# Split keys and queries kept in DRAM as six slots side by side, and fetched as one transfer

## What was changed

Six slots in DRAM, one transfer for a group.

The DRAM tensors hold, for each of the 256 rows, six slots in place of three parts ahead of the rows. A store writes the six slots in three transfers: for keys slots 0-2 from parts 0-2, slots 3-4 from parts 0-1, slot 5 from part 0; for queries part 0 three times, part 1 twice, part 2 once. A fetch reads a group into 96 rows (number of the head x 6 + slot) in one transfer, or in two of 48 rows for layer 1's keys. The semaphore counts follow.

```diff
+def store_parts(eng, kind, to, src, sem):
+    rows, _, n = src.shape
+    for slot, part, many in RUNS:
+        of = src[:, 0:many, :] if kind == "k" else src[:, part:part + 1, :].to_broadcast([rows, many, n])
+        eng.dma_start(to[:, slot:slot + many, :], of).then_inc(sem, DMA)
...
 prepare_sp, store:
-        sp.dma_start(kn.dram["kready"][x["b"], :, P * x["j"]:P * x["j"] + P, c0:c0 + n].rearrange("a p k -> p a k"),
-                     p.ks[:, x["k"] % p.RING, :, 0:n]).then_inc(kept.sem, DMA)
+        store_parts(sp, "k", kn.dram["kready"][x["b"], P * x["j"]:P * x["j"] + P, :, c0:c0 + n],
+                    p.ks[:, x["k"] % p.RING, :, 0:n], kept.sem)
...
 prepare_act:
-                act.wait_ge(kept.sem, kept.at(k // p.RING))
+                act.wait_ge(kept.sem, kept.at(x["stored"]))
...
 head_sp, a split:
-            sp.dma_start(dst[:, P * u.j:P * u.j + P, c0:c0 + n].rearrange("a p k -> p a k"),
-                         a.split_at[u.f][2][:, :, 0:n]).then_inc(stored[u.f].sem, DMA)
+            store_parts(sp, u.kind, dst[P * u.j:P * u.j + P, :, c0:c0 + n], a.split_at[u.f][2][:, :, 0:n], stored[u.f].sem)
...
 head_sp, a fetch:
-            for s, pq, n in RUNS:
-                for k in range(n):
-                    r0 = HD * (s + k)
-                    for it, to, src, part in (("q", a.qaug, "qparts", pq), ("k", a.kaug, "kparts", k)):
-                        if it in u.what:
-                            sp.dma_start(to[r0:r0 + HD, u.g:u.g + u.k, :, :].rearrange("p g j k -> p (g j) k"),
-                                         w[src][part, h0:h1, :].rearrange("(h d) k -> d h k", d=HD)).then_inc(by.sem, DMA)
-                            n_of(u.by)
+            for it, to, src in (("q", a.qaug, "qparts"), ("k", a.kaug, "kparts")):
+                if it in u.what:
+                    sp.dma_start(to[0:R_MASK, u.g:u.g + u.k, :, :].rearrange("p g j k -> p (g j) k"),
+                                 w[src][h0:h1, :, :].rearrange("(h d) s k -> (d s) h k", d=HD)).then_inc(by.sem, DMA)
+                    n_of(u.by)
...
 head_ready_sp, a fetch (keys of layer 1; queries and layer 2's keys as above):
-                        for t in range(2):
-                            r = r0 + HD // 2 * t
-                            sp.dma_start(a.kaug[r:r + HD // 2, u.g, :, :], piece(keys[u.b, k])[c, t, :, h:h + HG, :]).then_inc(by.sem, DMA)
+                for t in range(2):
+                    sp.dma_start(a.kaug[r * t:r * t + r, u.g, :, :],
+                                 piece(keys[u.b])[c, t, h:h + HG, :, :, :].rearrange("h i s k -> (i s) h k")).then_inc(by.sem, DMA)
...
 build:
-                         ... ("kparts", [3, D, S2], BF16), ("qparts", [3, D, T], BF16), ("kready", [B, 3, D, S2], BF16), ("qready", [B, 3, D, T], BF16)
+                         ... ("kparts", [D, 6, S2], BF16), ("qparts", [D, 6, T], BF16), ("kready", [B, D, 6, S2], BF16), ("qready", [B, D, 6, T], BF16)
```

More of the change, by code:

```diff
@@ L80, in fence @@
                 eng.wait_ge(sem, value)
+RUNS = ((0, 0, 3), (3, 1, 2), (5, 2, 1))
+def store_parts(eng, kind, to, src, sem):
[3 more added lines that the diff above has]
+        eng.dma_start(to[:, slot:slot + many, :], of).then_inc(sem, DMA)
 def flat2(a):
@@ L175, in __init__ @@
         self.chunks, self.splits, s, k = [], dict(pool=0, dve=0), 0, 0
+        self.stores = [0] * self.RING
         self.swaps = [0] * self.RING
@@ L192, in __init__ @@
                     c["keys"][-1]["swap"] = self.swaps[k % self.RING]
+                    c["keys"][-1]["stored"] = self.stores[k % self.RING]
+                    self.stores[k % self.RING] += len(RUNS) if by else 1
                     s, k = s + 1, k + 1
@@ L360, in prepare_close @@
     for k in range(p.RING):
-        many = len(range(k, p.n_keys, p.RING))
-        kn.sema(f"p_k{k}", DMA).close(many)
+        kn.sema(f"p_k{k}", DMA).close(p.stores[k])
         names.append(f"p_k{k}")
@@ L369, in prepare_close @@
     return [(kn.sema(n).sem, kn.sema(n).base) for n in names]
-RUNS = ((0, 0, 3), (3, 1, 2), (5, 2, 1))
 R_MASK = 16 * 6
@@ L711, in head_dma_counts, with head_stored @@
     return a.dmas[name]
+def head_stored(a, u):
+    before = a.dmas.get(f"stored{u.f}", 0)
+    a.dmas[f"stored{u.f}"] = before + len(RUNS)
+    a.stored_of[u.kind, u.b, u.k, u.j] = (u.f, before, before + len(RUNS))
 def head_sp(kn, a):
@@ L767, in head_sp @@
             sp.wait_ge(split[u.by].sem, split[u.by].at(u.n + 1))
-            sp.dma_start(dst[:, P * u.j:P * u.j + P, c0:c0 + n].rearrange("a p k -> p a k"),
-                         a.split_at[u.f][2][:, :, 0:n]).then_inc(stored[u.f].sem, DMA)
-            a.stored_of[u.kind, u.b, u.k, u.j] = (u.f, n_of(f"stored{u.f}"))
+            store_parts(sp, u.kind, dst[P * u.j:P * u.j + P, :, c0:c0 + n], a.split_at[u.f][2][:, :, 0:n], stored[u.f].sem)
+            head_stored(a, u)
         elif u.kind == "loads":
@@ L817, in head_ready_sp @@
     row = lambda t: t.rearrange("(c p) n -> p c n", p=P)
-    piece = lambda t: t.rearrange("(c t h i) k -> c t i h k", c=DC, t=2, h=H // DC)
+    piece = lambda t: t.rearrange("(c t h i) s k -> c t h i s k", c=DC, t=2, h=H // DC)
     splits = [x for x in plan.units if x.kind in ("q", "k")]
@@ L828, in store @@
             sp.wait_ge(split[x.by].sem, split[x.by].at(x.n + 1))
-            sp.dma_start(to[x.b, :, P * x.j:P * x.j + P, c0:c0 + n].rearrange("a p k -> p a k"),
-                         a.split_at[x.f][2][:, :, 0:n]).then_inc(stored[x.f].sem, DMA)
-            a.stored_of[x.kind, x.b, x.k, x.j] = (x.f, n_of(f"stored{x.f}"))
+            store_parts(sp, x.kind, to[x.b, P * x.j:P * x.j + P, :, c0:c0 + n], a.split_at[x.f][2][:, :, 0:n], stored[x.f].sem)
+            head_stored(a, x)
     def load(x):
@@ L884, in head_ready_sp @@
                 for f in range(2):
-                    last = max(n for (_, b, *_), (at, n) in a.stored_of.items() if b == u.b and at == f)
+                    last = max(n for (_, b, *_), (at, _, n) in a.stored_of.items() if b == u.b and at == f)
                     sp.wait_ge(stored[f].sem, stored[f].at(last))
@@ L890, in head_ready_sp @@
             h0, h1 = HG * HD * u.g, HG * HD * (u.g + u.k)
[L891 to L899, removed]
-                        for t in range(2):
-                            r = r0 + HD // 2 * t
-                            sp.dma_start(a.kaug[r:r + HD // 2, u.g, :, :], piece(keys[u.b, k])[c, t, :, h:h + HG, :]).then_inc(by.sem, DMA)
[L903 to L907, removed]
+            if "q" in u.what:
+                sp.dma_start(a.qaug[0:R_MASK, u.g:u.g + u.k, :, :].rearrange("p g j k -> p (g j) k"),
+                             queries[u.b, h0:h1, :, :].rearrange("(h d) s k -> (d s) h k", d=HD)).then_inc(by.sem, DMA)
+                n_of(u.by)
+            if "k" in u.what and rope:
+                c, h, r = u.g // (NG // DC), HG * (u.g % (NG // DC)), R_MASK // 2
+                for t in range(2):
+                    sp.dma_start(a.kaug[r * t:r * t + r, u.g, :, :],
+                                 piece(keys[u.b])[c, t, h:h + HG, :, :, :].rearrange("h i s k -> (i s) h k")).then_inc(by.sem, DMA)
+                    n_of(u.by)
+            elif "k" in u.what:
+                sp.dma_start(a.kaug[0:R_MASK, u.g:u.g + u.k, :, :].rearrange("p g j k -> p (g j) k"),
+                             keys[u.b, h0:h1, :, :].rearrange("(h d) s k -> (d s) h k", d=HD)).then_inc(by.sem, DMA)
+                n_of(u.by)
             if "k" in u.what:
@@ L957, in head_split @@
         kn.settle(eng, own, eng.tensor_tensor(src, src, a.mask[1][:, u.b:u.b + 1].to_broadcast([P, n]), ALU.mult))
-    before = a.stored_of[u.kind, u.b, u.k, u.j][1] - 1
+    before = a.stored_of[u.kind, u.b, u.k, u.j][1]
     if before:
@@ L2328, in build @@
         kn.dram = {}
-        for n, s, dt in (("xs", [XTILES * P + 2 * N, D], F32), ("ys", [XTILES * P, D], F32), ("kparts", [3, D, S2], BF16),
-                         ("qparts", [3, D, T], BF16), ("maskrow", [B, S2], BF16),
-                         ("keys", [B, D, S2], F32), ("kready", [B, 3, D, S2], BF16), ("qready", [B, 3, D, T], BF16), ("values", [B, P, KT, D], F32)):
+        for n, s, dt in (("xs", [XTILES * P + 2 * N, D], F32), ("ys", [XTILES * P, D], F32), ("kparts", [D, 6, S2], BF16),
+                         ("qparts", [D, 6, T], BF16), ("maskrow", [B, S2], BF16),
+                         ("keys", [B, D, S2], F32), ("kready", [B, D, 6, S2], BF16), ("qready", [B, D, 6, T], BF16), ("values", [B, P, KT, D], F32)):
             kn.dram[n] = nc.dram_tensor(n, s, dt).ap()
```

## What the kernel has to compute

```python
for layer in (0, 1, 2):                       # 16 heads, 16 numbers each
    q = layernorm(x) @ Wq + bq                # layer 1: rotary turn of q and k, and a mask
    k, v = ctx @ Wk + bk, ctx @ Wv + bv
    s = einsum("bhtd,bhcd->bhtc", q, k) * scale
    x = x + tanh(g_x[layer]) * (softmax(s) @ v @ Wo + bo)
    x = x + tanh(g_f[layer]) * ffn[layer](layernorm(x))   # quantised linear, or experts
```

## Baseline

| | before |
|---|---|
| time, median of 3 runs | 4198.43 us (4198.1 to 4203.25) |
| profiled execution, its own time | 4194.82 us |
| its span, granted TensorE clock | 4193.6 us, 0.931 |
| PE busy | 3592.3 us (86%) |
| DVE busy | 2199.6 us (52%) |
| ACT busy | 2082.3 us (50%) |
| DMA | 236788 packets, 383.78 MB, 92 GB/s |
| queue q1 (SyncE's) | 192022 packets, 248.07 MB, 27.6% of 16 engines |

### Profiler output for the unedited kernel

How to read it: one execution, slowest core, us unless ns; L and a number is a source line. 1 busy time by engine, 2 the same in 40 slices (tenths; PEclk the granted TensorE clock), 3 DMA queues, 4 the chain that set the end, 5 groups by cost and what they waited for, 6 DMA issues and landing times.

```text
span 4193.6 us, 54282 instructions
## 1 busy us (share of the span) xinstructions
PE 3592.3 (86%) x19494; PEld 1921.9 (46%) x19494; DVE 2199.6 (52%) x3456; ACT 2082.3 (50%) x4574; POOL 606.6 (14%) x617
## 2 busy tenths in 40 slices
PE   5999999988579999998895899999989788794993
PEld 2334343335223333334793233333259555583993
DVE  6766666727467777763104777777530211342332
ACT  2566666652136666664333366666723322352661
POOL 2111111002142512001202101100010100003013
PEclk8999999999779999998998799999989899996996
DMA  8142424124544423204646523432065500303556
GB/s 148 32 64 47 64 51 64 12 86 148 160 100 66 100 46 60 40 1 148 216 159 155 100 36 56 52 52 33 1 211 203 182 32 32 112 1 127 187 179 99
DMA packets 236788, 383.78 MB, mean 92 GB/s; under 512 B 46203, under 2 KB 163523, under 8 KB 234347
## 3 DMA queue, kind: packets, MB, share of 16 engines
q1 hardware_dynamic: 192022, 248.07, 27.6%
q0 software_dynamic: 27360, 98.58, 7.7%
q10 hardware_dynamic: 17141, 33.66, 2.2%
HBM read 281.09 MB, written 94.68 MB: 90 GB/s over the span
## 4 chain that ended last, share of the span: by engine, by line
PE 68%; DVE 16%; DMA 5%; issue 5%; ACT 3%; POOL 2%; SPq 1%; ACTq 0%; another core or an unknown queue 0%; DVEq 0%; POOLq 0%
PE pv L1194 13%; PE m L1158 10%; DVE mxp L1045 10%; PE s L1180 9%; PE h L2115 8%; PE y L2124 8%; PE s L1132 2%; PE s L1449 2%; PE m L1215 2%; PE y L1466 2%; PE h L273 2%; PE h L281 2%; PE m L1207 1%; PE s L1142 1%; PE m L1201 1%
## 5 line engine op out<-in xcount | busy, mean ns | idle before, releaser
L1045 DVE TENSOR_REDUCE mxp<-m 128x1 f32<-128x802 f32 x1536 | 1446.3, 987 | 518.5 <-PE m L1158 516.5
L1281 ACT ACTIVATE e_t<-s 128x512 f32<-128x512 f32 (+1 forms) x2496 | 1357.1, 599 | 709.7 <-PE s L1180 708.6
L1158 PE MATMUL m<-kaug,qaug 97*128 97x401 bf16 x3072 | 811.2, 347 | 136.3 <-DMA qaug<-qready 56.3
L1180 PE MATMUL s<-qaug,kaug 100*128 100x512 bf16 (+1 forms) x2496 | 862.8, 384 | 24.4 <-ACT e_t L1281 11.8
L1194 PE MATMUL pv<-e_t,v 128*32 128x512 f32 (+1 forms) x4992 | 669.8, 609 | 0.1
L1180 PEld LDWEIGHTS s<-qaug,kaug 100*128 100x128 bf16 (+1 forms) x2496 | 235.4, 101 | 696.2 <-ACT e_t L1281 482.2
L1158 PEld LDWEIGHTS m<-kaug,qaug 97*128 97x128 bf16 x3072 | 274.5, 99 | 538.2 <-DVE mxp L1045 223.7
L2124 PE MATMUL y<-w,hT 128*128 (+1 forms) x1504 | 345.0, 383 | 11.6 <-DVE hT L1963 11.6
L2124 PEld LDWEIGHTS y<-w,hT 128*128 128x128 f32 x1504 | 282.1, 193 | 48.2 <-issue 6.4
L2115 PE MATMUL h<-xtT,w 128*128 128x128 f32 x2496 | 295.8, 277 | 3.2 <-issue 3.1
L2115 PEld LDWEIGHTS h<-xtT,w 128*128 128x128 f32 x2496 | 289.1, 194 | 4.4 <-issue 3.5
(11 more groups left out here) (287 smaller groups left out, 3348.7 us busy)
## 6 DMA issues: line engine op xcount, KB each, us to landing
w<-in_L_w POOLq DMA_DIRECT2D x78, 1024.0 KB, 5.4
w<-in_L_w SPq DMA_DIRECT2D x24, 1024.0 KB, 13.4
kaug<-kparts SPq DMA_DIRECT2D x96, 200.1 KB
kaug<-kready SPq DMA_DIRECT2D x192, 100.1 KB
kaug<-kready SPq DMA_DIRECT2D x96, 200.1 KB
p_ctx<-in_ctxT SPq DMA_DIRECT2D x36, 512.0 KB, 4.6
values<-p_vb ACTq DMA_DIRECT2D x36, 512.0 KB
kready<-p_ks SPq DMA_DIRECT2D x36, 384.0 KB
```

The source lines that it names most:

```text
L1045: dve.tensor_reduce(a.mxp[:, u.g % 2, half, n:n + 1], a.m_slot[u.m % 2][:].rearrange("p (a n) -> p a n", a=2)[:, :, 0:PIECE + 1], AX.XY, A ...
L1158: m = pe.matmul(slot[:, 512 * k:512 * k + PIECE + 1], a.qaug[0:R_MAX, u.g, j, P * qc:P * qc + P], a.kaug[0:R_MAX, u.g, j, k0:k0 + PIECE + ...
L1180: pe.matmul(slot[0:KW[u.k], :], a.kaug[0:R_ALL, u.g, u.j, P * u.k:P * u.k + KW[u.k]], a.qaug[0:R_ALL, u.g, u.j, :], start=True, stop=True) ...
L1281: act.activation(a.e_t[0:KW[u.k], e % 2, u.j, :], a.s_slot[u.s % 3][0:KW[u.k], :], ACT.Exp).then_inc(s_free.sem, 1)
```

## Expected

TensorE was taken to set the end, with DMA transfers the limit at the seams. From 4198 us, -17 us at five seams, -5 us for first operands and maxima rows and +5 us for doubled stores gave 4181 us, range 4156 to 4204.

## Measured

About level: a run takes 0.42% less time than it did.

The changed kernel takes 4182.86 us (median, 4180.6 to 4190.37) against 4203.25 us (4198.1 to 4206.77) of the kernel before in the same comparison: ratio 0.9958, 95% interval 0.9942 to 0.9973, so 0.4% faster (the two medians alone give 0.9951). Its profiled execution has a span of 4188.3 us at a granted clock of 0.93. A second measurement gave 4167.13 against 4191.93 us, ratio 0.9941 (0.992 to 0.9961).

A forecast was written before the change was run, and what follows sets the result against it.

The forecast's parts named there:

- The rows set the rate: At the seams, transfers into 16 rows are slow (123 to 131 GB/s); one into 96 rows should near 190 GB/s.
- A seam wins 3.5 us net, five times: Starts of batches and layers: 1.58 MB in about 10 us instead of 15, less 1.5 us for the store; -17 us.
- -5 us: Gain forecast for layer 0's first operands and the maxima rows that queue behind the fetches, together 5 us.
- The doubled stores cost 1.5 us at a seam and 5 us elsewhere: Six slots stored, not three: later fetch at each seam; +5 us at layer 0's start and in the preparations.
- The strongest other way: Small packets limit wide transfers; doubled stores delay layer 0's start and two key preparations 5 us each: 4213 us; slower: 0.17.

## Afterwards

### Why the prediction was right in the total and wrong in its terms

The prediction was 4181 us, and the time is 4182.86 us. The kernel is faster for the reason that was named: a fetch into 96 rows moves its bytes 1.6 to 1.7 times as fast as fetches into 16 rows, 197 and 223 GB/s in two stretches that had 123 and 131 GB/s. With the fetches alone put back to 16 rows at a time the kernel took 4222.15 us, more than the 4190.63 us of the kernel before beside it. But the terms of the sum were far too small on both sides. It had 30 us of gain (5 us of shorter transfer at each of five seams, that is the starts of batches 1 to 3 in layer 0 and of layers 1 and 2, and 5 us for the first operands and the rows of maxima) and 12.5 us of cost for the stores of six slots in place of three (1.5 us at each seam and 5 us elsewhere). Measured were about 60 us and about 39 us. That the total came out so close is luck: the two errors cancelled. Against the kernel before, the forecast was 17 us less; measured were 20.4 us less (4203.25 us before) and, in a second measurement of the same kernel, 24.8 us less (4167.13 against 4191.93 us).

**The rows set the rate: right.** With everything else of the change kept and only the fetches cut back to 16 rows at a time, the kernel took 4222.15 us; cut instead into four transfers that each write 96 rows (48 for layer 1's keys), it took 4169.92 us beside it, 0.9942 of the kernel before. So neither the number of issues nor the order in DRAM is what made the fetches fast, and the rows are worth 52 us. Packets of 3202 B at the start of a batch took 400 ns before, 418 ns with 16 rows in the new layout, and 239 ns in the changed kernel, at 123, 121 and 197 GB/s.

The Trainium skill, "SBUF — State Buffer", section "Door 1: The DMA port swizzle", has rows 0 to 15 reach 4 of 16 ports, with 104 GB/s measured at 1 MiB and about 109 GB/s as the limit; by its formula 96 rows reach all 16. The traces agree that few rows are slow, but 121 and 123 GB/s, in stretches that hold fetches into 16 rows and little else, lie above that limit, and the measurement decides. The section "Can I just issue two DMAs to hit both halves?" of that page adds that two transfers in flight are not fused; six transfers of 16 rows, queued one behind the other, ran no faster here than the 121 GB/s shown. No run here looked at single ports, so that the ports are the reason is not shown.

**A seam wins 3.5 us net, five times: too small, most of all at layer 1's start.** By the starts of the same matmuls in both traces, the three batch starts of layer 0 won 14.4 us together, 4.8 each (6.5 each in the trace of that second measurement), and layer 2's start 6.5 us (7.1). At layer 1's start 14.7 us were won (13.6), and only some 4 of them by the queries' fetch, for which TensorE waited 28.9 us before and 25.0 us after. The rest is a step that the prediction folded into its "-5 us" with the start of layer 0: the rows of maxima that return to `qaug` through SyncE's queue. TensorE's wait for them, which is gone in the changed kernel, and the chain before in that place (start, length, what):

```profile
PE s L1180 <- DMA qaug<-tm: 9.7, 1, 9.7
```

```profile
1179.66 0.23 DVE tm L1064
...
1181.14 12.68 DMA qaug<-tm
```

Those three small transfers, 4 KB each, landed after a median of 11.9 us, because fetches of layer 1's keys were still ahead of them on a part of the DMA engines. Among the single packets of the trace, 24 of the 48 packets of 256 B that belong to them start before 1183 us and the other 24 only after 1189 us, as the packets of 3202 B of the keys come to their end. In the kernel before these fetches went into 8 rows each. A stretch with these fetches under way before, one after (48 rows), and one of the kernel with 16 rows at a time:

```profile
1160.00:1180.00 20.00, 15.17 (x37) 2.32 (x35) 18.85 (x28) 0.29 (x1) 0.00 (x0) 0.50 0.52 110
```

```profile
1140.00:1160.00 20.00, 17.46 (x42) 2.74 (x42) 19.53 (x22) 3.26 (x4) 0.00 (x0) 0.50 0.96 175
```

```profile
1175.00:1195.00 20.00, 17.61 (x42) 2.73 (x42) 19.53 (x21) 3.26 (x4) 0.00 (x0) 0.50 1.05 130
```

The last three numbers of a row are TensorE's granted clock, the DMA share and GB/s. A DMA share of 0.52 at 110 GB/s means that half of the 16 engines worked: 8 or 9 packets are under way for 95% of that stretch, and 16 to 19 for most of the one after. With 48 rows the queue is empty in time, and the small transfers land in 1.7 us. The Trainium skill, "DMA: Bandwidth & Descriptors", section "Why a DMA increments its semaphore by 16 and not by 1", says that a transfer is spread over the largest number of engines up to 16 that divides the slowest dimension of both its sides, which for 8 rows is 8; the share of 0.52 agrees. With 16 rows at a time all engines work, the small transfers land after 4.1 us, TensorE waits 0.7 us for them, and 7.7 us are still won between 1111 and 1200 us of the kernel before. So this part of the gain needs no wide fetch, only one that all engines take part in.

**The doubled stores cost 1.5 us at a seam and 5 us elsewhere: the step that failed.** The prediction said that most of the added bytes fit beside the rest, from a DMA share of 45% in the preparation of layer 1's keys. It spoke of some 20 MB; in all it was 39 MB (133.63 MB written against 94.68 MB). With the fast fetches taken away and the doubled stores kept, the kernel is 31.5 us slower than before (4222.15 against 4190.63 us; the ratio's interval, 1.0045 to 1.0088, is 19 to 37 us), and that still has the gain of 7.7 us in it, so the stores cost about 39 us in that kernel. By the starts of its matmuls it lost 6.6 us before the first maxima of layer 0, 2.0 us at each of the three batch starts, close to the 1.5 us forecast, 6.0 us from there to layer 1, and 16.5 us between 2000 and 2280 us of the kernel before.

The last is where the prediction had not looked. Its share of 45% is that of the preparation of layer 1's keys. The experts of layer 1 load weights and context and also prepare the keys of layer 2, and there the changed kernel lost 11.2 us between 2000 and 2035 us and 9.2 us more until 2280 (8.4 and 4.2 us in the second trace). The engines were nearly full there before, as these stretches of the kernel before show:

```profile
1995.00:2005.00 10.00, 7.05 (x19) 4.69 (x18) 5.13 (x11) 3.71 (x8) 7.87 (x8) 0.72 0.93 242
2005.00:2012.00 7.00, 7.00 (x24) 4.56 (x23) 3.73 (x6) 3.16 (x6) 4.18 (x5) 0.91 0.99 321
2012.00:2020.00 8.00, 6.85 (x24) 4.18 (x22) 4.39 (x7) 4.55 (x10) 1.52 (x2) 1.00 0.96 259
```

The added writes lengthened that: the first expert tile's load stood behind them on SyncE's queue (TensorE's waits for such tiles went from 66.2 to 75.0 us over the whole kernel), and ScalarE waited longer for the buffers that they empty (43.0 us in place of 16.5). With the keys of layers 1 and 2 stored as three parts again and still fetched into 48 or 24 rows, the kernel took 4157.53 us against 4167.13 us of the changed kernel beside it, 9.6 us less; with the same bytes in three times the issues it took 4157.49 us. It is the bytes and not the issues. The remaining doubled stores (layer 0's keys, and all queries) were not taken away in any run.

**The sum.** Measured in the terms of the prediction: the rows 52 us, the transfers of 8 rows about 8 us, against about 39 us for the stores, which gives -21 us. That sum has to come out, as it is made of the same three times (4222.15, 4169.92 and 4190.63 us); what it shows is the size of the terms. The gain was 30 us more than forecast and the cost 27 us more, and the range held because these errors had opposite signs. The 39 us are the price beside slow fetches. What the stores cost beside the fast ones was measured for the keys of layers 1 and 2 alone, the 9.6 us.

**The strongest other way** (wide transfers no faster, 4213 us, 15 us more than before) did not happen. With narrow transfers and doubled stores the kernel is indeed on that side, and further: 31.5 us more than before.

**Left open.** Between 3150 and 3414 us, mostly in layer 2's feed-forward part, in which no key or query is stored in slots or fetched, every one of the six traces of changed kernels loses 4 to 7.5 us against the one trace of the kernel before, also the one that is late. In all but the one trace before, TensorE waits there 11 to 12 us for a tile of VectorE's (`hT`). Whether that lies in the trace before, whose execution took 4194.82 us and so less than the median of its kernel, or in something that all changed kernels share was not tried.

### What to carry to other kernels

Read the rate of a stretch beside its DMA share: engines that were all busy at 120 GB/s here were not short of work but wrote too few rows at a time, and one transfer over many rows (or four, each over many rows) was the cure, however many issues it took. A share near one half with a full queue was another fault, half of the engines left out. Look for small, urgent transfers queued behind such bulk; at layer 1's start they gained more than the bulk. If the wider layout must be paid in written bytes, price them in the stretch where the engines are already full, and keep the copies on the reading side where they can be: the keys kept as three parts and fetched twice were 9.6 us faster than the keys stored six times (with a sixth product that takes another part of the key than the reference needs, so that kernel shows the time and is no replacement).

### What the runs showed of the hardware that was not expected

Three. A fetch cut by head into four transfers of 96 rows ran faster at the same seam than the single transfer of 96 rows, 229 against 197 GB/s (211 in the second trace), its packets of 3202 B at a median of 152 ns and not 239 (226). The medians show no gain from it (0.9942 of the kernel before, against 0.9958 and 0.9941 for the single transfer in two other measurements), and why it is faster was not tried. Where the engines were full, the issues took longer with more bytes: 12 stores held SyncE's queue for 16.17 us, and the same number with half the bytes for 8.10 us. And the rate does not follow the rows alone: fetches into 8 rows, on half of the engines, ran at 110 GB/s with packets of 3202 B at a median of 245 ns, and fetches into 16 rows, on all engines, at 130 GB/s with about 400 ns.
